# A graph layer's node rows stored without their norm, which becomes a column of the row and a factor in the edge loop

### What is the reference?

```python
h = maximum(layernorm(x), 0)
m = clifford_linear(h[src] * rel[edge_type], msg_w, msg_b)
gate = sigmoid(rel[edge_type] @ gate_w.T + gate_b)
norm = maximum(deg_src[src] * deg_dst[dst], 1.0) ** (-0.5)
h_agg = segment_sum(m * gate * norm, dst)
out = x + clifford_linear(h + h_agg, upd_w, upd_b)
```

### What was edited?

The node rows go to `h_tab` unscaled, each lot as soon as its rows are layernormed. Column 256 is a constant 1, column 257 the source norm, which is stored by itself in two DMAs of 6,272 single elements. The table's row grows from 257 to 258 floats. In the edge loop `multiply` becomes three instructions of 257 columns, each with its own per-row norm as the scalar. The gate work of ScalarE moves from the end of the preparation into the pairs from 29 on. GpSimd clears the accumulator lot by lot. In the folded steps the weight product and `finish_tile` move from the odd step's quarter 0 to its quarter 2.

```diff
@@ prepare, SyncE
-                def store_lot(n):
-                    lot = DVE_LOTS[n]
-                    sp.wait_ge(dve_rows, n + 1)
-                    sp.dma_start(dram["h_tab"][lot * LOT * P:(lot + 1) * LOT * P, :]...,
+                def store_lot(lot):
+                    sp.wait_ge(h_ready, lot_done(lot))
+                    sp.dma_start(dram["h_tab"][lot * LOT * P:(lot + 1) * LOT * P, 0:z.DX]...,
                                  acc[:, lot * LOT:(lot + 1) * LOT, 0:z.DX]).then_inc(hs_out[batch_of[lot]], 16)
+                sp.wait_ge(ones_col, 1)
                 for pair in range(PAIRS):
-                    if pair >= MIXED:
-                        sp.wait_ge(norm_col, 1)
-                        while lots < 2 + pair - MIXED:
-                            store_lot(lots)
-                            lots += 1
                     store_pair(pair)
                     if pair + 2 < PAIRS:
                         load_row(pair + 2)
-                for n in range(lots, len(DVE_LOTS)):
-                    store_lot(n)
+                    if lots < LOTS and lot_done(lots) <= pair + 2:
+                        store_lot(lots)
+                        lots += 1
...
+                sp.wait_ge(norm_out, 32)
@@ prepare, ScalarE
-                def scale(n):
...
-                    for k in range(lot * LOT, lot * LOT + LOT):
-                        last = nc.scalar.activation(acc[:, k, 0:D], acc[:, k, 0:D], ACT.Copy, scale=src_norm[:, k:k + 1])
...
+                def store_norm(n):
                     act.wait_ge(norm_ready, 1)
+                    half = z.NT // 2
+                    act.dma_start(dram["h_tab"][n * half * P:(n + 1) * half * P, z.DX:z.DR].rearrange("(t p) d -> p t d", p=P),
+                                  src_norm[:, n * half:(n + 1) * half].rearrange("p (t d) -> p t d", d=1),
+                                  allow_slow_non_contiguous=True).then_inc(norm_out, 16)
...
+                    if GATES <= pair:
+                        gates(pair - GATES)
+                    if MIXED < pair <= MIXED + 2:
+                        store_norm(pair - MIXED - 1)
@@ prepare, GpSimd
+                nc.gpsimd.memset(acc[:, 0:z.NT, D:D + 1], 1.0).then_inc(ones_col, 1)
...
+                def clear(lot):
+                    lot0, lot1 = batches[batch_of[lot]]
+                    pool.wait_ge(hs_out[batch_of[lot]], 16 * (lot1 - lot0))
+                    pool.wait_ge(h_turned, lot_done(lot))
+                    nc.gpsimd.memset(flat(acc[:, lot * LOT:(lot + 1) * LOT, :]), 0.0).then_inc(cleared, 1)
...
+                    if pair >= MIXED:
+                        clear(pair - MIXED)
+                for lot in range(PAIRS - MIXED, LOTS - 3):
+                    clear(lot)
@@ prepare, VectorE
-                nc.vector.tensor_copy(acc[:, 0:z.NT, D], src_norm[:, :]).then_inc(norm_col, 1)
-                for lot in DVE_LOTS:
-                    dve.wait_ge(h_turned, lot_done(lot))
-                    for k in range(lot * LOT, lot * LOT + LOT):
-                        last = nc.vector.tensor_scalar(acc[:, k, 0:D], acc[:, k, 0:D], src_norm[:, k:k + 1], None, ALU.mult)
-                    last.then_inc(dve_rows, 1)
@@ stage_4, TensorE, relate
-                        if c is not None and q == 2:
-                            turn_tile(c)
-                        if c is not None and q == 0:
-                            multiply_tile(c)
+                        if c is not None:
+                            if odd:
+                                multiply_tile(c)
+                            else:
+                                turn_tile(c)
...
-                                relate(i, q, c if q == (0 if odd else 2) else None)
+                                relate(i, q, odd, c if q == 2 else None)
@@ stage_4, VectorE
-                        product = ps_rel[q % 2][:, :, 0:z.DX]
-                        nc.vector.tensor_tensor(product, product, hrow[:, odd, places(q), :], ALU.mult).then_inc(msg_ready[q], 1)
+                        for k in range(TRI):
+                            product, rows = ps_rel[q % 2][:, k, 0:z.DX], hrow[:, odd, TRI * q + k, :]
+                            last = nc.vector.scalar_tensor_tensor(out=product, in0=product, scalar=rows[:, z.DX:z.DR],
+                                                                  in1=rows[:, 0:z.DX], op0=ALU.mult, op1=ALU.mult)
+                        last.then_inc(msg_ready[q], 1)
...
-                                rest(i, q, c if odd and q == 0 else None)
+                                rest(i, q, c if odd and q == 2 else None)
```

More of the change, by code:

```diff
@@ L76, in __init__ @@
         self.DM = D + 2
+        self.DR = D + 2
         self.FLAT = self.NT * COUNT
@@ L112, in prepare @@
         MIXED = -(-(z.NT - ALONE) * 3 // 5)
-        ACT_LOTS = [5, 7, 10, 12]
-        DVE_LOTS = [lot for lot in range(LOTS) if lot not in ACT_LOTS]
+        GATES = 29
         acc = t["acc"]
@@ L236, in prepare @@
         row_out = [sem(f"row_stored{n}") for n in range(2)]
-        norm_col = sem("norm_col_ready")
-        dve_rows = sem("hs_dve_rows")
-        act_rows = sem("hs_act_rows")
+        ones_col = sem("ones_column_set")
+        norm_out = sem("norm_column_stored")
         batches = [(0, 5), (5, 9), (9, LOTS - 3), (LOTS - 3, LOTS)]
@@ L314, in store_pair @@
                                  base_row[:, s, :, :]).then_inc(row_out[s], 16)
-                def store_lot(n):
-                    lot = DVE_LOTS[n]
-                    sp.wait_ge(dve_rows, n + 1)
-                    sp.dma_start(dram["h_tab"][lot * LOT * P:(lot + 1) * LOT * P, :].rearrange("(t p) d -> p t d", p=P),
+                def store_lot(lot):
+                    sp.wait_ge(h_ready, lot_done(lot))
+                    sp.dma_start(dram["h_tab"][lot * LOT * P:(lot + 1) * LOT * P, 0:z.DX].rearrange("(t p) d -> p t d", p=P),
                                  acc[:, lot * LOT:(lot + 1) * LOT, 0:z.DX]).then_inc(hs_out[batch_of[lot]], 16)
@@ L429, in row @@
                     nc.scalar.copy(flat(base_row[:, s, :, :]), ps_out[s][:, :]).then_inc(row_ready, 1)
-                def scale(n):
-                    lot = ACT_LOTS[n]
+                def store_norm(n):
                     act.wait_ge(norm_ready, 1)
-                    act.wait_ge(h_turned, lot_done(lot))
-                    for k in range(lot * LOT, lot * LOT + LOT):
-                        last = nc.scalar.activation(acc[:, k, 0:D], acc[:, k, 0:D], ACT.Copy, scale=src_norm[:, k:k + 1])
[L437 to L441, removed]
+                    half = z.NT // 2
+                    act.dma_start(dram["h_tab"][n * half * P:(n + 1) * half * P, z.DX:z.DR].rearrange("(t p) d -> p t d", p=P),
+                                  src_norm[:, n * half:(n + 1) * half].rearrange("p (t d) -> p t d", d=1),
+                                  allow_slow_non_contiguous=True).then_inc(norm_out, 16)
@@ new lines, in gates @@
+                def gates(n):
+                    if n < z.KT:
+                        if n == 0:
+                            act.wait_ge(prod_ready, 1)
+                        at_least(act, logit_ready, n - 1)
+                        nc.scalar.activation(junk[n % 2], prod[:, n, 0:D], ACT.Copy, accum_out=logit[:, n:n + 1]).then_inc(logit_ready, 1)
+                    elif n == z.KT:
+                        act.wait_ge(logit_ready, z.KT)
+                        nc.scalar.activation(gate[:, :], logit[:, :], ACT.Sigmoid, bias=gate_b[:, :]).then_inc(gate_ready, 1)
+                        act.wait_ge(gate_ready, 1)
+                    elif n <= 2 * z.KT:
+                        k = n - z.KT - 1
+                        nc.scalar.activation(gated[:, k, 0:D], rel[:, k, :], ACT.Copy, scale=gate[:, k:k + 1]).then_inc(gated_ready, 1)
+                    elif n == 2 * z.KT + 1:
+                        nc.scalar.copy(gated[:, :, D], gate[:, :]).then_inc(gated_ready, 1)
+                        act.wait_ge(gated_ready, z.KT + 2)
+                        nc.scalar.copy(t["table"][:, :, 0, :], gated[:, :, :]).then_inc(table_ready, 1)
+                    elif n == 2 * z.KT + 2:
+                        act.dma_start(dram["rg_tab"][0:(z.KT - 1) * P, :].rearrange("(k p) d -> p k d", p=P),
+                                      gated[:, 0:z.KT - 1, 0:z.DR]).then_inc(stored, 16)
+                        act.dma_start(dram["rg_tab"][(z.KT - 1) * P:z.R, :],
+                                      gated[0:z.RL, z.KT - 1, 0:z.DR]).then_inc(stored, 16)
+                    elif n == 2 * z.KT + 3:
+                        nc.scalar.activation(logit[:, 0:1], t["eps"][:, :], ACT.Sqrt)
@@ L448, in _ @@
                 turned_back(0)
-                left, lots = EARLY * PART, 0
+                left = EARLY * PART
                 for pair in range(PAIRS):
@@ L558, in add_x @@
                     nc.gpsimd.tensor_tensor(base_row[:, s, :, :], base_row[:, s, :, :], x_row[:, s, :, :], ALU.add).then_inc(x_added, 1)
```

(32 more changed lines are left out.)

### What does the profiler show before the change?

How to read it: one execution, slowest core, us unless ns; L and a number is a source line. 1 busy time by engine, 2 the same in 40 slices (tenths; PEclk the granted TensorE clock), 3 DMA queues, 4 the chain that set the end, 5 groups by cost and what they waited for, 6 DMA issues and landing times. The chain is left out here.

```text
span 2346.7 us, 55502 instructions
## 1 busy us (share of the span) xinstructions
PE 2241.1 (96%) x18731; PEld 2190.0 (93%) x18731; DVE 2023.2 (86%) x2734; ACT 1880.0 (80%) x2577; POOL 1646.6 (70%) x1711
## 2 busy tenths in 40 slices
PE   5899389999999999999999999999999999999999
PEld 4789289999999999999999999999999999999987
DVE  8898678888888888888888888888888888888877
ACT  6875478888888888888888888888888888888875
POOL 7733577777777777777777777777777777777731
PEclk9899689999999999999999999999999999999999
DMA  9244944554555555555555555555555555555536
GB/s 311 90 148 146 288 129 132 132 132 132 132 130 138 141 137 139 141 141 138 141 140 138 140 141 140 139 141 137 139 140 137 137 140 137 136 139 139 135 84 208
DMA packets 262813, 340.68 MB, mean 145 GB/s; under 512 B 35381, under 2 KB 210835, under 8 KB 262767
## 3 DMA queue, kind: packets, MB, share of 16 engines
q0 software_dynamic: 76768, 212.01, 34.3%
q1 hardware_dynamic: 180415, 122.83, 17.9%
q10 hardware_dynamic: 5584, 5.24, 0.8%
HBM read 299.66 MB, written 40.29 MB: 145 GB/s over the span
## 5 line engine op out<-in xcount | busy, mean ns | idle before, releaser
L956 POOL DMA_INDIRECT hrow<-h_tab,idx x1563 | 1478.5, 946 | 491.5 <-issue 463.0
L1105 PE MATMUL ps_rel<-table,one 128*128 128x258 f32 x12504 | 1610.2, 285 | 27.5 <-ACT one L1023 23.2
L1105 PEld LDWEIGHTS ps_rel<-table,one 128*128 128x128 f32 x12504 | 1544.8, 190 | 33.1 <-issue 30.7
L1015 ACT ACTIVATE one<-typ_b,rel_id 128x768 fp32r<-128x768 f16 x783 | 675.6, 929 | 2.9 <-DMA typ_b<-typ_row 2.9
L1219 DVE TENSOR_TENSOR ps_rel<-ps_rel,hrow 128x771 f32<-128x771 f32 x521 | 503.6, 967 | 191.4 <-PE ps_rel L1105 168.7
L1008 ACT CAST high<-ps_rel 128x771 fp32r<-128x771 f32 x521 | 419.5, 805 | 307.1 <-DVE ps_rel L1219 306.9
L1023 ACT ACTIVATE one<-one 128x2304 fp32r<-128x2304 f32 x261 | 557.3, 2135 | 0.0
L1225 DVE TENSOR_TENSOR low<-ps_rel,high 128x771 fp32r<-128x771 f32 x521 | 500.1, 960 | 40.5 <-ACT high L1008 23.6
L1124 PE MATMUL ps_sum<-high,member 128*128 128x258 f32 x1563 | 396.7, 282 | 2.4 <-DVE acc L1239 2.4
L1124 PE MATMUL ps_sum<-low,member 128*128 128x258 f32 x1563 | 395.9, 282 | 0.0
L1124 PEld LDWEIGHTS ps_sum<-high,member 128*128 128x128 f32 x1563 | 296.4, 190 | 2.6 <-issue 2.6
(11 more groups left out here) (140 smaller groups left out, 987.9 us busy)
## 6 DMA issues: line engine op xcount, KB each, us to landing
typ_b<-typ_row SPq DMA_DIRECT2D x261, 192.0 KB
hrow<-h_tab,idx POOLq DMA_INDIRECT x1563
base_out<-work SPq DMA_DIRECT2D x49, 256.0 KB, 2.1
work<-in_x SPq DMA_DIRECT2D x48, 256.0 KB, 2.9
acc<-in_x SPq DMA_DIRECT2D x6, 1792.0 KB, 15.3
h_tab<-acc SPq DMA_DIRECT2D x10, 899.5 KB, 10.5
acc<-base_out SPq DMA_DIRECT2D x50, 128.0 KB
out<-acc SPq DMA_DIRECT2D x50, 128.0 KB
```

What stands on the lines that cost most here:

```text
L956: nc.gpsimd.indirect_dma_start(rows, None, dram[table], bass.IndirectOffsetOnAxis(ap=index, axis=0)).then_inc(landed, 16)
L1015: last = nc.scalar.activation(one[:, g, k, :].rearrange("p (r n) -> p r n", r=TRI), typ_b[:, g, :, 0:2 * P], ACT.Abs, bias=t["rel_id"][:, ...
L1105: mm = nc.tensor.matmul(ps_rel[q % 2][:, m, 0:z.DM], one[:, g, k, col:col + P], t["table"][:, k, a, :], start=(k == 0 and a == 0), stop=(k ...
```

### How long did it take before?

| | |
|---|---|
| median of three runs | 2350.2 us (2348.58 to 2351.11) |
| the profiled execution's own time | 2348.42 us |
| its span | 2346.7 us |
| mean granted TensorE clock | 0.981 |
| PE busy | 2241.1 us (96%) |
| VectorE (DVE) busy | 2023.2 us (86%) |
| ScalarE (ACT) busy | 1880.0 us (80%) |
| GpSimd (POOL) busy | 1646.6 us (70%) |
| `prepare` to the edge loop's first instruction on VectorE | 294.16 us |
| gathers: first and last start | 296.1 and 2259.0 us |

### Did it help?

| | before | after |
|---|---|---|
| median | 2349.39 us (4 runs) | 2404.45 us (4 runs, 2403.56 to 2407.05) |
| profiled execution: its time, its span | 2348.42, 2346.7 us | 2405.31, 2403.6 us |
| start of the edge loop's first VectorE instruction | 294.16 us | 275.75 us |
| first to last start of the product of `multiply` | 308.35 to 2279.13 us | 290.43 to 2335.74 us |
| unfolded step, mean of the first 12 | 14.52 us | 15.12 us |

The account below looks back on a forecast made before the run. The prediction took TensorE as busy almost without a gap in the edge loop, with VectorE and GpSimd not far behind. It summed 2350 - 25 (preparation) + 3 (norm column) + 13 (late VectorE) = 2341 us, range 2320 to 2378 us.

Parts of the forecast that it names:

- The product's length: Edge loop, each quarter of a step: three 257-column products take about 1.28 us instead of one of 967 ns, adding 0.3 us.
- The idle time as room: VectorE in the edge loop: most of the added 0.3 us a quarter vanishes in some 0.43 us of idle time.
- That term of 13 us: Edge loop: tile work of folded steps sometimes makes VectorE late, 0.1 us a step on average, 13 us over 131 steps.
- The strongest way to the other side: Edge loop: short products hold VectorE 481 ns each; with tile work the loop grows 52 us, to 2380 us; slower overall 0.26.
- Moving the weight product: Folded steps of the edge loop: the move adds no work; no time was given for it.
- The preparation: Before the edge loop: VectorE's scaling, late stores and ScalarE's scalings go, so it ends about 25 us sooner.
- The 3 us for the norm column: Preparation: storing the norm as 12,544 single elements, not priced from the rows, takes some 3 us of the gain.

### Why was the prediction wrong?

Forecast were 2341 us and a faster kernel; measured were 2404.45 us, a ratio of 1.024.

**The main cause.** The edge loop's product, lengthened from 0.97 to 1.28 us, stands twice in a loop of dependences that takes one step: product on VectorE; on ScalarE the copy of it and, queued behind, the one-hot types; on TensorE the relation rows of two quarters, made from those one-hots; on VectorE the next product and the work queued behind it; and round again. That loop had about 0.05 us to spare, so the unfolded step grew from 14.52 to 15.12 us, a folded pair of steps from 30.53 to 31.82 us, and the edge loop by 74.5 us. With the product alone put back to one instruction the kernel took 2336.38 us.

**The product's length: right.** Three short products were put at 1.28 us, from two such instructions that took 0.88 us together. The timeline shows 1.26 to 1.28 us.

**The idle time as room: wrong, and the step that failed.** VectorE idled 0.43 us in each quarter, and the prediction let the added 0.3 us vanish in it but for 13 us in all. That term of 13 us measured 74.5 us. The idle time lay mostly ahead of the products of quarters 1 and 3, where VectorE waited for TensorE's relation rows; these hung on ScalarE's one-hots, which hung on VectorE's previous product. An idle gap inside a loop of dependences that sets the step can't be filled by lengthening a link of that loop. Two kernels show it, each measured once. With 67 us in 1000 less work on VectorE, taken from instructions that run beside ScalarE's copy, the changed kernel still took 2403.86 us. With ScalarE's last one-hot instruction cut from 2.13 to 1.49 us and all VectorE work in place, it took 2333.75 us.

**The strongest way to the other side: nearer in time, wrong in its reason.** It gave 2380 us, 24 us too low, if each short product held VectorE for its full 481 ns and so filled the idle time. The short products start 0.40 us apart, and VectorE is busy 909 us in 1000, with waits left; it was not full.

**Moving the weight product: wrong by 8 us.** It was said to add no work, and no cost was given for it. With it alone put back to quarter 0, the kernel took 2396.08 us, and a folded pair fell from 31.82 to 31.64 us. Why it costs that is open. The move puts the weight product into the same one of two interleaved loops of dependences as the tile's turn, which may be the reason; this was not tried.

**The preparation: right in its direction, too large.** Forecast were 22 us sooner (25, less 3 for the norm column); measured were 18.4 us. The 3 us for the norm column are the term that was too small. With its single-element stores left out the loop began at 269.49 us, 24.7 us sooner than in the kernel before and 6.3 us sooner than with them, and the time was 9.0 us lower; the way from the degree count to the loop was 35.4 us instead of 44.8 us. So these stores cost 6 to 9 us, two to three times what was left for them. Five accumulator clears of GpSimd, 7.8 us, now end the preparation in the row stores' place; what they cost was not tried.

On method, the Trainium skill (Perfetto Trace Analysis, Optimization Strategy) says to take the engine that is to be sped up, look for the gaps on it, and follow the semaphore that each one waits for back to the instruction that raises it. On the trace before, the gap ahead of VectorE's product leads to TensorE, which has no gap itself there; the semaphore that its relation product waits for leads on to ScalarE's one-hots and back to VectorE's product, with 0.22 us between the one-hots' end at 370.21 us and the relation product at 370.43 us. The trace agrees that the way leads to what sets the time; the prediction added up idle time instead.

### What carries over to other kernels?

Before an instruction is lengthened "into idle time", follow what ends that idle time, across all engines, until you come back to the instruction itself or reach work that is free of it. If you come back, add up the lap and compare it with the step: only the difference is room. To find such a lap on the chip, shorten one instruction of each engine that is suspected; the one with low utilization may be the one that counts, as ScalarE here, busy 803 us in 1000.

### What did the runs show of the hardware?

Three products of 257 columns took 1.10 us with two operands and 1.28 us with a scalar as the third, where one of 771 columns took 0.97 us: successive starts lay 0.34 and 0.40 us apart.

Stores of single elements are dear. The two of the changed kernel moved 24.5 KB each, and took 11.7 and 24.2 us from issue to landing, while 899.5 KB landed in 6.2 us at the median. DMA queues between 236 and 276 us of the changed kernel (packets, MB, share of 16 engines):

```profile
q1 hardware_dynamic: 5704, 5.56, 57.5%
q10 hardware_dynamic: 12576, 0.05, 44.1%
```

For 0.05 MB these stores held the 16 engines for 44.1% of the stretch, some 22 ns a packet of 4 bytes; the other queue's packets, 975 bytes on average, took some 65 ns each. The Trainium skill (DMA: Bandwidth & Descriptors, Specifications) puts the least transfer for full rate at 512 B, with a read-modify-write below it. The rows agree that such packets are slow for their bytes; they don't show what is done inside one.

Some VectorE instructions between SBUF tensors were slowed beside GpSimd's work. A comparison of 262 columns took 0.35 us before, with GpSimd idle, and 2.77 us after:

```profile
239.22 2.77 DVE L766 TENSOR_SCALAR mask<-one_hi,rel_id 128x262 f32<-128x262 f32 x1
```

Beside it GpSimd ran an addition from 239.03 us and a clear until 241.84 us:

```profile
239.03 1.27 POOL L554 TENSOR_TENSOR work<-work 128x512 f32<-128x512 f32 x1
240.24 1.60 POOL L560 MEMSET acc<- 128x1806 f32 x1
```

By the Trainium skill (SBUF — State Buffer, SBUF: two separate sides), VectorE, in some of its instructions, and GpSimd use the same pair of ports, which one of them holds for a whole instruction while the other waits. The rows agree: the comparison ends 0.15 us after the clear, and in the kernel without the norm's stores, where it fell between two of GpSimd's instructions, it took 0.36 us. It cost nothing here, since VectorE then idled for 16.93 us.
